# Score banks and maxima banks: four B banks, three single A banks, maxima read by 512 columns

**Trace summary.** The page is one execution under the profiler, slowest core; times in us unless marked ns, Lnnn a source line. Parts: engine busy times, 40 slices in busy tenths (PEclk is TensorE's granted clock), DMA queues, the critical chain, the costliest instruction groups (busy, mean ns, idle before and its releaser), DMA issues.

```text
span 1077.0 us, 19054 instructions
## 1 busy us (share of the span) xinstructions
PE 979.7 (91%) x6680; PEld 546.5 (51%) x6680; DVE 831.6 (77%) x1514; ACT 832.0 (77%) x1593; POOL 360.8 (33%) x478
## 2 busy tenths in 40 slices
PE   1279999999999999999999999999988479999998
PEld 1144454444544444454444544544432368888886
DVE  6387888888888888888888888898880647776865
ACT  2437889889888888889889888888854058988985
POOL 7543444345444445444445344441150000000000
PEclk9657999999999999999999999999975669999999
DMA  3582535255362534635355362564300003314310
GB/s 88 101 150 45 116 70 111 59 105 100 67 120 58 116 70 84 118 70 109 62 102 100 68 118 58 116 159 78 117 2 2 2 2 78 79 21 69 63 37 10
DMA packets 32712, 83.48 MB, mean 78 GB/s; under 512 B 10945, under 2 KB 17737, under 8 KB 26217
## 3 DMA queue, kind: packets, MB, share of 16 engines
q1 hardware_dynamic: 31488, 81.30, 37.6%
q10 hardware_dynamic: 1128, 0.97, 0.3%
HBM read 15.98 MB, written 1.11 MB: 16 GB/s over the span
## 4 chain that ended last, share of the span: by engine, by line
PE 69%; ACT 18%; DVE 5%; issue 3%; SPq 2%; DMA 2%; ACTq 0%; POOLq 0%; POOL 0%; DVEq 0%
PE PV L721 19%; PE B L688 16%; ACT probs L567 13%; PE A L655 9%; PE A L808 3%; PE A L809 3%; PE A L810 3%; PE B L808 3%; PE B L809 3%; PE B L699 3%; PE B L810 3%; ACT parts L512 2%; PE B L627 1%; PE B L745 1%; PE PV L793 1%
## 5 line engine op out<-in xcount | busy, mean ns | idle before, releaser
L567 ACT ACTIVATE probs<-B 128x512 f32<-128x512 f32 x1024 | 533.4, 599 | 84.8 <-PE B L688 84.2
L940 DVE TENSOR_REDUCE mx<-A 128x1 f32<-128x1024 f32 x256 | 313.4, 1224 | 116.7 <-PE A L655 115.0
L688 PE MATMUL B<-stageQ,stageK 50*128 50x512 f32 (+2 forms) x1280 | 376.0, 403 | 0.9 <-DMA stageQ<-nmT 0.3
L655 PE MATMUL A<-stageK,stageQ 48*128 48x512 f32 (+2 forms) x1536 | 316.9, 384 | 25.1 <-DMA stageQ<-parts 20.4
L688 PEld LDWEIGHTS B<-stageQ,stageK 50*128 50x128 f32 x1280 | 193.5, 196 | 179.3 <-ACT probs L567 107.0
L721 PE MATMUL PV<-probs,vh 128*32 128x512 f32 x2048 | 282.1, 624 | 0.0
L947 DVE TENSOR_REDUCE mx<-A 128x1 f32<-128x896 f32 x256 | 276.5, 1080 | 0.0
L655 PEld LDWEIGHTS A<-stageK,stageQ 48*128 48x128 f32 x1536 | 193.5, 194 | 48.7 <-issue 22.7
L699 PE MATMUL B<-ident,dm 64*128 64x64 f32 x512 | 123.3, 241 | 15.1 <-ACT nmT L552 9.7
L430 POOL CAST nmp<-nm 128x4 fp32r<-128x4 f32 x64 | 13.9, 217 | 347.2 <-DVE nm L959 347.2
L699 PEld LDWEIGHTS B<-ident,dm 64*128 64x128 f32 x512 | 71.4, 139 | 63.9 <-ACT nmT L552 36.7
(11 more groups left out here) (141 smaller groups left out, 1024.1 us busy)
## 6 DMA issues: line engine op xcount, KB each, us to landing
stageK<-parts SPq DMA_DIRECT2D x64, 320.0 KB, 5.5
stageQ<-parts SPq DMA_DIRECT2D x64, 256.0 KB, 3.4
stageK<-parts SPq DMA_DIRECT2D x64, 160.0 KB, 5.7
stageQ<-parts SPq DMA_DIRECT2D x64, 128.0 KB, 3.6
stageQ<-parts SPq DMA_DIRECT2D x64, 64.0 KB, 3.2
stageQ<-nmT SPq DMA_DIRECT2D x256, 4.0 KB
parts<-in_w SPq DMA_DIRECT2D x2, 2048.0 KB, 9.2
gates_a<-scratch SPq DMA_DIRECT2D x2, 1536.0 KB, 14.4
```

The lines of the kernel that those rows point to most:

```text
L567: act.activation(probs[:, (BT * t + c) % PROBS, :], B[e % BRING][:, :], ACT.Exp)\
L655: return pe.matmul(out_, query_rows(k, i, v, DOT, P * r, P), key_rows(k, j, v, DOT, c0, cn), start=True, stop=True, skip_group_check=True)
L688: return pe.matmul(out_, key_rows(k, j, v, SHIFTED, P * r, P), query_rows(k, i, v, SHIFTED, c0, cn), start=True, stop=True, skip_group_che ...
L940: dve.tensor_reduce(mx[:, n % 2, r, 0:1], A[0][:, :], AX.X, ALU.max).then_inc(a_free, 1)
```

**Starting point.**

| | before |
|---|---|
| median of 3 runs, us | 1079.29 |
| lowest and highest, us | 1076.48, 1080.8 |
| profiled execution: its own time, us | 1078.84 |
| profiled execution: span in the trace, us | 1077.0 |
| busy PE, DVE, ACT, POOL, us | 979.7, 831.6, 832.0, 360.8 |
| mean granted TensorE clock | 0.937 of full speed |
| chain that ended last | PE 69%, ACT 18%, DVE 5%, issue 3% |

**Computes.**

```python
x = x + attention(layernorm(x))     # 16 heads of 8 channels, full softmax over 2048 keys
x = x + moe(layernorm(x))           # 8 experts of width 512, gated by top-p 0.8
# attention, per head:
#   scores = q @ k.T / sqrt(8) * decay_mask(|t_q - t_k|)   # mix of two decays ** distance
#   probs  = softmax(scores);  out = probs @ v
```

**Change tried.** The eight PSUM banks are divided anew: three single A banks (a ring, one bank for 512 columns of A scores) instead of four in two pairs, four B banks instead of three, and PV as before. Each 512-column piece of A signals by itself and is reduced by itself (512, 512, 512, then 384 and the 128 with the mask), into five columns of `mx` instead of three. Piece n waits until piece n - 3 has been read.

```diff
-BRING = 3
+BRING = 4
+ARING = 3
+FREED = 5
+def a_read(n):
+    m, c = divmod(n, BT)
+    return FREED * m + (c + 1 if c < BT - 1 else FREED)
-        A = [ctx.enter_context(nc.psum_tensor(f"A{i}", [P, 2 * QB], F32)) for i in range(2)]
+        A = [ctx.enter_context(nc.psum_tensor(f"A{i}", [P, QB], F32)) for i in range(ARING)]
-        quarter = [A[0][:, 0:QB], A[0][:, QB:2 * QB], A[1][:, 0:QB], A[1][:, QB:2 * QB]]
+        quarter = [A[0][:, :], A[1][:, :], A[2][:, :], B[3][:, :]]
+            def a_bank(m, c):
+                n = BT * m + c
+                if n >= ARING:
+                    pe.wait_ge(a_free, a_read(n - ARING))
+                return A[n % ARING][:, :]
             def a_first(m):
-                if m >= 1:
-                    pe.wait_ge(a_free, 3 * (m - 1) + 1)
-                a_product(A[0][:, QB:2 * QB], k, i, r, i ^ 1, 1, 0, QB)
-                a_product(A[0][:, 0:QB], k, i, r, steps_between_halves(i)[0], 0, 0, QB).then_inc(a_made, 1)
+                a_product(a_bank(m, 0), k, i, r, i ^ 1, 1, 0, QB).then_inc(a_made, 1)
+                a_product(a_bank(m, 1), k, i, r, steps_between_halves(i)[0], 0, 0, QB).then_inc(a_made, 1)
             def a_second(m):
-                if m >= 1:
-                    pe.wait_ge(a_free, 3 * m)
-                a_product(A[1][:, 0:QB], k, i, r, steps_between_halves(i)[1], 0, 0, QB)
-                own = A[1][:, QB:2 * QB]
+                a_product(a_bank(m, 2), k, i, r, steps_between_halves(i)[1], 0, 0, QB).then_inc(a_made, 1)
+                own = a_bank(m, 3)
                 a_product(own[:, 0:256], k, i, r, i, 2, 256 * (1 - r // 2), 256)
                 ...
+            def quarter_maximum(m, c, width):
+                n, r = divmod(m, BT)
+                dve.wait_ge(a_made, BT * m + c + 1)
+                dve.tensor_reduce(mx[:, n % 2, r, c:c + 1], A[(BT * m + c) % ARING][:, 0:width], AX.X, ALU.max)\
+                    .then_inc(a_free, 1)
             def maxima_first(m):
-                dve.wait_ge(a_made, 2 * m + 1)
-                dve.tensor_reduce(mx[:, n % 2, r, 0:1], A[0][:, :], AX.X, ALU.max).then_inc(a_free, 1)
+                for c in range(2):
+                    quarter_maximum(m, c, QB)
             def maxima_second(m):
-                dve.wait_ge(a_made, 2 * m + 2)
-                dve.tensor_reduce(mx[:, n % 2, r, 1:2], A[1][:, 0:896], AX.X, ALU.max).then_inc(a_free, 1)
+                quarter_maximum(m, 2, QB)
+                quarter_maximum(m, 3, QB - P)
                 ...
-                dve.tensor_tensor_reduce(dm[:, n % 3, r, :], A[1][:, 896:1024], masks[:, k % 2, :], 1.0, -3.0e38,
-                                         ALU.mult, ALU.max, mx[:, n % 2, r, 2:3]).then_inc(a_free, 1)
+                dve.tensor_tensor_reduce(dm[:, n % 3, r, :], own[:, QB - P:QB], masks[:, k % 2, :], 1.0, -3.0e38,
+                                         ALU.mult, ALU.max, mx[:, n % 2, r, 4:5]).then_inc(a_free, 1)
```

More of the change, by code:

```diff
@@ L148, in build_program @@
         vh = sb("vh", [P, 2, T, 32])
-        mx = sb("mx", [P, 2, BT, 3])
+        mx = sb("mx", [P, 2, BT, FREED])
         nm = sb("nm", [P, 2, BT])
@@ L411, in mask @@
                 if k >= 2:
-                    pool.wait_ge(a_free, 3 * T * (k - 1))
+                    pool.wait_ge(a_free, FREED * T * (k - 1))
                 for n in range(N):
@@ L945, in maxima_second @@
                 k = m // T
-                dve.wait_ge(a_made, 2 * m + 2)
-                dve.tensor_reduce(mx[:, n % 2, r, 1:2], A[1][:, 0:896], AX.X, ALU.max).then_inc(a_free, 1)
+                quarter_maximum(m, 2, QB)
+                quarter_maximum(m, 3, QB - P)
+                own = A[(BT * m + 3) % ARING]
                 if m % T == 0:
@@ L951, in maxima_second @@
                     dve.wait_ge(b_made, SCORES[m - 3 * BT] + BT)
-                dve.tensor_tensor_reduce(dm[:, n % 3, r, :], A[1][:, 896:1024], masks[:, k % 2, :], 1.0, -3.0e38,
-                                         ALU.mult, ALU.max, mx[:, n % 2, r, 2:3]).then_inc(a_free, 1)
+                dve.tensor_tensor_reduce(dm[:, n % 3, r, :], own[:, QB - P:QB], masks[:, k % 2, :], 1.0, -3.0e38,
+                                         ALU.mult, ALU.max, mx[:, n % 2, r, 4:5]).then_inc(a_free, 1)
             def maxima_of(n):
-                dve.wait_ge(a_free, 3 * BT * (n + 1))
+                dve.wait_ge(a_free, FREED * BT * (n + 1))
                 if n >= 2:
```

**Forecast.** TensorE was taken to bound the attention loop. A new wait of 256 x 0.45 = 115 us, less 18 us of waits on ScalarE, left about 97 us more: 1176 us, range 1125 to 1215.

**Effect.** Slower: a run takes 12.8% more time than it did.

| | before | after |
|---|---|---|
| median of 4 runs, us | 1080.05 | 1219.23 |
| lowest and highest, us | 1076.48, 1087.0 | 1213.7, 1226.07 |
| span of the profiled execution, us | 1077.0 | 1224.3 |

The ratio is 1.1283, with a 95% interval of 1.1193 to 1.1373: the kernel is slower by 139 us.

A forecast was written before the change was run, and what follows sets the result against it.

The forecast's parts named there:

- TensorE bounds the loop before, with some 18 us of its own idle time to win: Attention loop: TensorE busy 155.71 of 160 us; more B banks give back at best some 18 us over about 680.
- The fourth piece must wait for a read of its own step: A ring of three banks: the fourth piece takes the first piece's bank; before, no piece waited for its own step's read.
- The read of 512 columns takes about 0.65 us, and releases the bank in about 0.05: VectorE's read of one A piece: 1.125 ns a column, about 0.65 us, with a signal of about 0.05 each way.
- The first piece is ready 0.50 us into the step and its read begins at 0.55: First A piece of a step: ready at about 504.05 in a step from 503.55, its read ending near 504.7.
- The fourth piece moves from 0.80 to 1.25 us into the step, 0.45 us a step: TensorE, in order, stands about 0.45 us in every step with nothing to fill it: 256 x 0.45 = 115 us.
- VectorE's narrower reads add little, some 0.16 us a step, and fit in: VectorE's smaller reads of A scores add some 0.16 us a step, which fits into steps of 3.1 us.
- the 18 us of older waits that were said to go under: TensorE's earlier waits on ScalarE, 18 us, disappear within the new 115 us wait, leaving about 97 us.
- The strongest way to the other side: Idle VectorE reads the first piece early, the fourth hardly waits, 18 us are won: about 1063 us; chance of faster 0.07.

**Why the forecast was right in its cause and too small in its size.**

The main cause of the slower kernel is the bank taken from the A scores. With three banks for four pieces a step, the fourth piece takes the bank of the first piece of the same step, and TensorE stands until VectorE has read that piece. With the fourth A bank given back, and the four narrower reads kept, the kernel took 1081.2 us, 0.9996 of the kernel before (0.9974 to 1.0018). With the same three B banks, the same narrow reads and three A banks instead of four, it took 1221.94 us. With the banks of the changed kernel and only the fourth piece moved behind the last B unit, it took 1149.62 us instead of 1219.23.

The prediction's steps, one by one:

- *TensorE bounds the loop before, with some 18 us of its own idle time to win.* It held as a bound: with four A banks TensorE was again busy 155.72 of 160 us. Whether a fourth B bank could win those 18 us without taking a bank of A was not tried: four banks of A, four of B and one for PV are nine, and there are eight. Beside the new wait it won nothing that can be seen: with three B banks in place of four the changed kernel took 1221.94 us.
- *The fourth piece must wait for a read of its own step.* Held: it starts at 502.25, after 0.55 us of idle TensorE, when one read of 0.69 us has ended. The Trainium skill, on the page "PSUM — Partial Sum Buffer", under "PSUM bank collisions raise a hardware error", asks that semaphores guard a bank against two engines using it at once; that is why the piece has to wait for the read and can't be written behind it. The runs here show what the wait costs, not what a collision does.
- *The read of 512 columns takes about 0.65 us, and releases the bank in about 0.05.* Nearly held: the chain shows 0.69 and 0.04. The Trainium skill, on the page "VectorE: DVE Perf Modes", in the table of the section on the errata of TRN2, gives 120 + columns cycles at 0.96 GHz for a PSUM source, an estimate of 0.66 us for 512 columns; the trace has 0.69.
- *The first piece is ready 0.50 us into the step and its read begins at 0.55.* This step failed. The 0.50 us are the modelled end of a matmul's record; by the semaphore events of the trace the piece was ready at 0.75, and its read began at 0.77 (500.73 to 501.50). The piece is second in TensorE's order, behind the first B unit of the step, which was ready at 0.51. When TensorE made the A piece ahead of that B unit, the A piece was ready at 0.51 and the B unit at 0.74; the read began 0.53 us into the step, the step fell from 3.29 to about 3.05 us and the time to 1158.61 us. The second A piece isn't what the read waits for: its signal came 0.01 us after the read had begun, and 0.08 us after with that piece put later in the program, where the time stayed at 1217.2 us. Why the second of two matmuls that the records start together is ready 0.23 us behind the first stays open.
- *The fourth piece moves from 0.80 to 1.25 us into the step, 0.45 us a step.* Mis-sized at both ends. It moved from 0.60 (the trace's record of its first matmul starts at 504.15) to 1.52, by 0.92 us. The step grew by 0.62 alone, because what comes from there to the next step took 2.07 us before and takes 1.77 after; the prediction had held that part the same. The B unit that follows now starts 0.10 us behind the fourth piece (502.25 to 502.35), where it started 0.35 us behind (504.15 to 504.50).
- *VectorE's narrower reads add little, some 0.16 us a step, and fit in.* Held: they add 0.13 us (2.35 us instead of 2.22), and the kernel with them and four A banks showed no difference.

The sum with the measured term: 256 steps x 0.62 us are 159 us, less the 18 us of older waits that were said to go under, 141 us; 139 us were measured. A count of all steps agrees: from step 24 to step 240 of the profiled executions, at the full clock in both, a mean step grew from 2.88 to 3.43 us, by an estimate 143 us in 256 steps. By the prediction's 0.45 us it was 97 us, and 1176 us; the missing 0.17 us a step, 44 us, put the time above the range's upper end of 1215 us. Of this the late first piece makes up 0.22 us a step, and the longer read 0.04. The two errors in the fourth piece's old start (0.20 us too late) and in the part behind it (0.30 us that came back) cancel for the most part, and that is luck.

The strongest way to the other side, that VectorE would read the first piece while TensorE is still busy with the second B unit and the third piece, did not come about: TensorE was through with them some 0.5 us before the read ended.

**What to carry to other kernels.**

Before a ring is made smaller, count how many pieces one step puts into it. With one bank fewer than pieces, the producer here waited inside its own step until a whole read of 0.69 us had ended (0.55 us of idle time a step), and the price is the landing, the read and the release, less what the producer still has to do in between. Independent work put into the wait halved the loss here (1149.62 us instead of 1219.23). Read the landing from the signal, or from when a consumer that stood idle really started, and not from the modelled end of a matmul: here the two lay 0.25 us apart. Count as well what the work behind the wait can make up by overlapping, which was 0.30 us a step here.

**What the runs showed of the hardware that was not expected.**

Two matmuls that the records start 0.01 us apart (500.73 and 500.74), with modelled ends of 0.50 us each, were not ready at the same time: the first, a B unit, signalled 0.51 us into the step, and the second, an A piece, 0.75. With the A piece made first it was the other way round, 0.51 for the A piece and 0.74 for the B unit. What read them follows: VectorE's read of the A piece began 0.77 us into the step when the piece came second and 0.53 when it came first, and ScalarE, reading the B unit, began at 0.82 us (505.14 in the step that began at 504.32) when the B unit came second.

In some of these records matmuls also stand out of the program's order, the second B unit (B unit 1) beside the first although an A piece lies between them, while their signals came in the order of the program (0.51, 0.75 and 0.78 us into the step with the second A piece put later).

Four reads of a quarter each cost VectorE little more than two reads of half: 2.35 us a step against 2.22, and 34 us of busy time over the run. Reads back to back overlap: the four start some 0.60 us apart, and one of 512 columns takes 0.69.
